# First dense stage of a graph network: where the division by the degrees stands, and who makes the low parts

### Which function is being tuned?

```python
def _mgcn_conv(x, edge_index, edge_type, rel, W_in, W_out, W_loop, b, n):
    e = edge_index.shape[1]
    half = e // 2
    m = x[src] * rel[edge_type]
    m = jnp.concatenate([m[:half] @ W_in, m[half:] @ W_out], 0)
    deg = jax.ops.segment_sum(jnp.ones((e,), x.dtype), dst, num_segments=n)
    norm = 1.0 / jnp.maximum(deg, 1.0)
    agg = jax.ops.segment_sum(m * norm[dst][:, None], dst, num_segments=n)
    return jnp.tanh(agg + x @ W_loop + b)
h = emb + res * _mgcn_conv(emb, edge_index, edge_type, rel1, W_in1, W_out1, W_loop1, b1, num_nodes)
```

### Which lines change?

In the first dense stage the two halves of the sums go into the matmuls unscaled. The node's own product goes into a PSUM bank of its own (`own`), and VectorE multiplies the sums' product by the inverse degrees and adds the own product to it (`combine`) before ScalarE's tanh, as the second dense stage does already. The degrees are clamped chunk by chunk instead of all at once. GpSimd makes the low parts of both halves. The orders of all four engines change with it.

```diff
-        own = lin if first else [s.ps(f"own{k}", [P, DC, CHUNK]) for k in range(2)]
+        own = [s.ps(f"own{k}", [P, DC, CHUNK]) for k in range(2)]
...
             def scaled_low(c, b, n, d, m):
-                low_part(pool, 1, c, b)
+                for h in range(2):
+                    low_part(pool, h, c, b)
 
             if first:
-                over_chunks(pool, (1, scaled_low), (1, previous_low), deep=DEEP)
+                over_chunks(pool, (0, scaled_low), (0, previous_low), deep=DEEP)
                 return
...
         def _(dve):
-            if first:
-
-                dve.tensor_scalar(K["deg"][:], K["deg"][:], 1.0, None, ALU.max).then_inc(clamped, 1)
-                dve.wait_ge(clamped, 1)
-
-            def scale(c, b, n, d, m):
+            def inverse(c, b, n, d, m):
+
+                dve.tensor_scalar(degrees(c), degrees(c), 1.0, None, ALU.max).then_inc(clamped, 1)
+                wait_apart(dve, clamped, c + 1, passed)
+                dve.reciprocal(degrees(c), degrees(c)).then_inc(inverted, 1)
...
+            def combine(c, b, n, d, m):
+
+                dve.wait_ge(lin_done, c + 1)
 
                 if first:
-                    dve.reciprocal(degrees(c), degrees(c)).then_inc(normed, 1)
-                    dve.wait_ge(normed, c + 1)
-                for h in range(2):
-                    dve.tensor_tensor(sums(h, c), sums(h, c), degrees(c).unsqueeze(2).to_broadcast([P, CHUNK, DC]),
-                                      ALU.mult).then_inc(scaled_done, 1)
...
+                    dve.wait_ge(inverted, c + 1)
+                    wait_past(dve, tr_done, c - 1)
+                    wait_past(dve, t_out[b], 16 * n)
+                else:
+                    wait_past(dve, h_lo, c - 1)
                 dve.tensor_tensor(h_t[:, b], lin[b][:], degrees(c).unsqueeze(1).to_broadcast([P, DC, CHUNK]),
                                   ALU.mult).then_inc(normed, 1)
                 dve.wait_ge(normed, c + 1)
                 dve.tensor_tensor(h_t[:, b], h_t[:, b], own[b][:], ALU.add).then_inc(combined, 1)
...
             if first:
-                over_chunks(dve, (3, residual), (1, scaled_low), (0, scale), (1, weights_low), deep=DEEP)
+                over_chunks(dve, (2, combine), (0, weights_low), (1, inverse), (2, residual), deep=DEEP)
...
         def _(pe):
...
-                if first:
-                    wait_past(pe, tanh_done, 2 * c - 2)
-                else:
-                    wait_past(pe, combined, c - 1)
+                wait_past(pe, combined, c - 1)
...
             if first:
-                over_chunks(pe, (0, linear), (1, to_rows), deep=DEEP)
+                over_chunks(pe, (2, to_rows), (0, linear), deep=DEEP)
...
             def scaled_high(c, b, n, d, m):
 
-                if not first:
-                    wait_past(act, lin_done, c - 1)
+                wait_past(act, lin_done, c - 1)
                 for h in range(2):
-                    if first:
-                        wait_apart(act, scaled_done, 2 * c + h + 1, act_passed)
                     act.copy(scaled[0][:, b, h], sums(h, c).rearrange("p n k -> p k n")).then_inc(scaled_hi, 1)
...
             def tanh(c, b, n, d, m):
...
+                act.wait_ge(combined, c + 1)
                 for o in range(DC):
-                    act.activation(h_t[:, b, o], lin[b][:, o, :] if first else h_t[:, b, o], ACT.Tanh,
-                                   bias=b_sb[:, o:o + 1]).then_inc(tanh_done, 1)
+                    act.activation(h_t[:, b, o], h_t[:, b, o], ACT.Tanh, bias=b_sb[:, o:o + 1]).then_inc(tanh_done, 1)
...
             if first:
-                over_chunks(act, (3, tanh), (1, first_high), (1, later_high), (1, previous_high), (4, copy_rows),
-                            (2, clear), deep=DEEP)
+                over_chunks(act, (0, scaled_high), (0, previous_high), (0, first_high), (2, tanh), (3, copy_rows),
+                            (1, clear), deep=DEEP)
```

More of the change, by code:

```diff
@@ L704, in phase_dense @@
         w_split = s.sem("w_split")
-        scaled_done = s.sem("scaled_done")
         scaled_hi = s.sem("scaled_hi")
@@ L710, in phase_dense @@
         lin_done = s.sem("lin_done")
+        normed = s.sem("normed")
+        combined = s.sem("combined")
         tanh_done = s.sem("tanh_done")
@@ L717, in phase_dense @@
             clamped = s.sem("clamped")
-            normed = s.sem("normed")
+            inverted = s.sem("inverted")
             cleared = s.sem("cleared")
@@ L737, in phase_dense @@
             x_in = [s.sem(f"x_in{k}") for k in range(DEEP)]
-            normed = s.sem("normed")
-            combined = s.sem("combined")
             centred = s.sem("centred")
@@ L885, in _, with scaled_low @@
         def _(dve):
-            if first:
-                dve.tensor_scalar(K["deg"][:], K["deg"][:], 1.0, None, ALU.max).then_inc(clamped, 1)
-                dve.wait_ge(clamped, 1)
-            def scale(c, b, n, d, m):
-                if first:
-                    dve.reciprocal(degrees(c), degrees(c)).then_inc(normed, 1)
-                    dve.wait_ge(normed, c + 1)
-                for h in range(2):
-                    dve.tensor_tensor(sums(h, c), sums(h, c), degrees(c).unsqueeze(2).to_broadcast([P, CHUNK, DC]),
-                                      ALU.mult).then_inc(scaled_done, 1)
-            def scaled_low(c, b, n, d, m):
-                low_part(dve, 0, c, b)
-                if not first:
-                    low_part(dve, 1, c, b)
+            def inverse(c, b, n, d, m):
+                dve.tensor_scalar(degrees(c), degrees(c), 1.0, None, ALU.max).then_inc(clamped, 1)
+                wait_apart(dve, clamped, c + 1, passed)
+                dve.reciprocal(degrees(c), degrees(c)).then_inc(inverted, 1)
+            def scaled_low(c, b, n, d, m):
+                for h in range(2):
+                    low_part(dve, h, c, b)
             def combine(c, b, n, d, m):
                 dve.wait_ge(lin_done, c + 1)
-                wait_past(dve, h_lo, c - 1)
+                if first:
+                    dve.wait_ge(inverted, c + 1)
[3 more added lines that the diff above has]
+                    wait_past(dve, h_lo, c - 1)
                 dve.tensor_tensor(h_t[:, b], lin[b][:], degrees(c).unsqueeze(1).to_broadcast([P, DC, CHUNK]),
@@ L968, in linear @@
                         product(pe, own[b][:, o, :], [v[:, 2, k, cols] for v in w],
-                                [v[:, b, k] for v in prev_parts], k == 0, not first and k == DC - 1)
+                                [v[:, b, k] for v in prev_parts], k == 0, k == DC - 1)
                     for h in range(2):
@@ L972, in linear @@
                             ins = product(pe, lin[b][:, o, :], [v[:, h, k, cols] for v in w],
-                                          [v[:, b, h, k] for v in scaled], not first and h == 0 and k == 0,
+                                          [v[:, b, h, k] for v in scaled], h == 0 and k == 0,
                                           h == 1 and k == DC - 1)
@@ L1014, in first_high @@
                 if isinstance(c, int) and c == 0:
-                    if first:
-                        scaled_high(c, *place)
                     act.wait_ge(w_in, 16 * (n_mat + (1 if first else 2)))
@@ L1027, in scaled_high @@
             def scaled_high(c, b, n, d, m):
-                if not first:
-                    wait_past(act, lin_done, c - 1)
+                wait_past(act, lin_done, c - 1)
                 for h in range(2):
-                    if first:
-                        wait_apart(act, scaled_done, 2 * c + h + 1, act_passed)
                     act.copy(scaled[0][:, b, h], sums(h, c).rearrange("p n k -> p k n")).then_inc(scaled_hi, 1)
-            def later_high(c, *place):
-                if not isinstance(c, int) or c > 0:
-                    scaled_high(c, *place)
             def h_high(c, b, n, d, m):
```

### What did one profiled run look like?

The page is one execution under the profiler, slowest core; times in us unless marked ns, Lnnn a source line. Parts: engine busy times, 40 slices in busy tenths (PEclk is TensorE's granted clock), DMA queues, the critical chain, the costliest instruction groups (busy, mean ns, idle before and its releaser), DMA issues. The chain is left out here.

```text
span 2895.1 us, 55633 instructions
## 1 busy us (share of the span) xinstructions
PE 2664.8 (92%) x20716; PEld 2516.5 (87%) x20716; DVE 2305.5 (80%) x3308; ACT 1874.3 (65%) x3175; POOL 1931.3 (67%) x2028
## 2 busy tenths in 40 slices
PE   2799999999999997979999999999999958859998
PEld 1699999999999996979999999999999958749998
DVE  5688888888888887978888888888888857746666
ACT  5676666666766665766766666667666636655543
POOL 3677777777777775547777777777777738843322
PEclk9999999999999998999999999999999979979999
DMA  7433333333333333343333333333333324431222
GB/s 228 139 104 106 106 106 106 106 106 106 106 106 106 106 106 102 131 147 102 105 106 107 106 106 106 105 106 106 106 106 106 106 85 132 134 113 56 65 70 68
DMA packets 163417, 313.21 MB, mean 108 GB/s; under 512 B 34381, under 2 KB 96269, under 8 KB 163189
## 3 DMA queue, kind: packets, MB, share of 16 engines
q0 software_dynamic: 79872, 218.21, 26.1%
q1 hardware_dynamic: 82389, 91.10, 9.8%
q10 hardware_dynamic: 928, 0.85, 0.1%
HBM read 264.16 MB, written 45.88 MB: 107 GB/s over the span
## 5 line engine op out<-in xcount | busy, mean ns | idle before, releaser
L609 PE MATMUL edge_rg<-edge_rel_hi,edge_hot 128*128 128x256 f32 x6656 | 1504.7, 289 | 22.2 <-DVE edge_hot L499 4.7
L609 PE MATMUL edge_rg<-edge_rel_lo,edge_hot 128*128 128x256 f32 x4992 | 1269.6, 283 | 0.0
L609 PEld LDWEIGHTS edge_rg<-edge_rel_hi,edge_hot 128*128 128x128 f32 x6656 | 1185.0, 191 | 81.1 <-DVE edge_hot L499 64.0
L432 POOL DMA_INDIRECT edge_xg<-h,src x832 | 788.8, 948 | 266.9 <-issue 224.6
L432 POOL DMA_INDIRECT edge_xg<-emb,src x832 | 789.2, 949 | 262.8 <-issue 228.2
L609 PEld LDWEIGHTS edge_rg<-edge_rel_lo,edge_hot 128*128 128x128 f32 x4992 | 956.7, 192 | 0.1
L449 ACT CAST edge_m_hi<-edge_rg 128x1024 fp32r<-128x1024 f32 x416 | 422.8, 1016 | 490.7 <-DVE edge_rg L508 490.7
L514 DVE TENSOR_TENSOR edge_m_lo<-edge_rg,edge_m_hi 128x1024 fp32r<-128x1024 f32 x416 | 509.5, 1225 | 224.0 <-ACT edge_m_hi L449 224.0
L456 ACT ACTIVATE edge_hot<-edge_typ,minus_type 128x512 fp32r<-128x512 f32 x832 | 527.0, 685 | 177.0 <-PE edge_typ L599 173.6
L499 DVE TENSOR_SCALAR edge_hot<-edge_typ,type_of 128x512 fp32r<-128x512 f32 x832 | 582.5, 742 | 7.7 <-ACT edge_hot L456 7.7
L508 DVE TENSOR_TENSOR edge_rg<-edge_xg,edge_rg 128x1024 f32<-128x1024 f32 x416 | 510.8, 1228 | 67.6 <-DMA edge_xg<-emb,src 19.9
(11 more groups left out here) (171 smaller groups left out, 3731.7 us busy)
## 6 DMA issues: line engine op xcount, KB each, us to landing
edge_xg<-emb,src POOLq DMA_INDIRECT x832, 2.8
edge_xg<-h,src POOLq DMA_INDIRECT x832, 2.8
set_x_rows<-in_x SPq DMA_DIRECT2D x25, 256.0 KB, 3.7
emb<-set_e_rows SPq DMA_DIRECT2D x25, 256.0 KB, 3.4
emb_t<-set_e_t SPq DMA_DIRECT2D x25, 256.0 KB, 2.9
dense_prev<-emb_t SPq DMA_DIRECT2D x25, 256.0 KB, 2.8
h_t<-dense_work SPq DMA_DIRECT2D x25, 256.0 KB, 2.0
h<-dense_work SPq DMA_DIRECT2D x25, 256.0 KB, 2.1
```

Source lines behind the costliest of these rows:

```text
L432: pool.indirect_dma_start(xg[:, GROUP * q + t, :], None, nodes, bass.IndirectOffsetOnAxis(ap=at, axis=0)).then_inc(gathered[q], 16)
L609: ins = pe.matmul(rg[q % 2][:, t, :], hot[:, q % 2, c, t * P:(t + 1) * P], part[:, c, :], start=(c == 0 and part is rel_hi), stop=(c == FULL))
```

### How fast was the old version?

| what | before |
|---|---|
| time, median of 3 | 2896.5 us |
| the profiled execution's own time, its span | 2896.94 us, 2895.1 us |
| busy share of the span: PE, PEld, DVE, ACT, POOL | 92%, 87%, 80%, 65%, 67% |
| mean granted TensorE clock | 0.979 |
| first instruction of the first dense stage (a weight load's issue) | 1149.48 us |
| first matmul of the stage, start of the tanh on the last chunk | 1162.81 us, 1285.15 us |
| first DMA issue of the next stage | 1291.37 us |
| issue of the first loads of `dense_prev` (four, 256 KB each), median to landing in the opening | 1151.85 us, 5.1 us |

### What was predicted before the run?

The prediction took TensorE to bound the first dense stage's steady part, unchanged over 25 chunks; 2.5 us saved at the opening and 1.4 us lost at the end made about 1.1 us less: 2895.4 us, range 2891.8 to 2900.0 us.

### Did it help?

About level: a run takes 0.25% more time than it did.

The changed kernel took 2904.5 us (median of 20 runs, 2902.17 to 2909.03) beside 2896.73 us for the kernel before (20 runs). The ratio is 1.0025 with a 95% interval of 1.0018 to 1.0032: slower by 7.8 us, outside the predicted range of 2891.8 to 2900.0 us.

| part of the stage, us | before | after | difference |
|---|---|---|---|
| first load's issue to first product | 13.33 | 10.39 | -2.94 |
| first to last product | 122.30 | 130.74 | +8.44 |
| last product to VectorE's first memset of the next stage | 6.38 | 8.10 | +1.72 |
| whole stage | 142.01 | 149.23 | +7.22 |

The account below looks back on a forecast made before the run.

Parts of the forecast that it names:

- the prediction's sum: First dense stage: nothing gained in the 25 chunks, first product 2.5 us earlier, end 1.4 us longer; net about 1.1 us less.
- that unloads an engine beside the limit: VectorE, first dense stage: two scalings and one low part off, two 0.68 us operations and a clamp on; gains nothing by itself.
- The strongest way to slower: GpSimd's three operations stretch, chain some 5.9 us, 0.25 us more a chunk, about 2901.5 us; slower by over 0.2%: chance 0.11.
- TensorE stays the limit: Steady part of the first dense stage: the new chain just fits beside TensorE's work, about 4.8 us a chunk.
- its chain: Split buffers free, ScalarE cast, two GpSimd low parts, own low part: about 5.0 us beside TensorE's 5.4 us.
- 2.5 forecast: Stage opening: weights' cast waits for own features' load at about 1156.5, first matmul near 1160.3 instead of 1162.81.
- 1.4 forecast: Stage end: the last tanh waits for the two new VectorE operations, 2 x 0.68 = 1.4 us.

Follow-up runs that it names:

- the rows copied later: Changed kernel with TensorE's products ahead of the transposes and ScalarE copying the rows of c-4 instead of c-3: 2915.71 us, ratio 1.0068 to the kernel before.

### Why was the prediction wrong?

**The main cause.** The change is slower because two VectorE operations of each chunk, the clamp of the degrees (new in the chunk loop) and the residual, have all their operands in SBUF and stand still until GpSimd's operation under way is over, and GpSimd had been given another such operation a chunk. Between 1180 and 1270 us the clamp took 0.80 us and the residual 1.16 us a chunk, beside 0.28 and 0.65 us with GpSimd idle: about 1.0 us of waiting a chunk. TensorE's transposes, and with them the products behind them, began only when the residual had ended (0.06 to 0.14 us after it in each of the 23 chunks from 1170 to 1285 us). The chunk went from 4.85 to 5.20 us, and the 25 chunks, whose change the prediction's sum had put at nothing, took 8.4 us more. With every operation and order of the change kept, but the clamp's result and the tanh's result in PSUM, the two took 0.42 and 0.65 us, and the kernel took 2892.28 us instead of 2904.5.

**Step that failed: "that unloads an engine beside the limit".** The prediction subtracted two scalings and a low part from VectorE and added two operations of 0.68 us and "a short clamp". By durations with GpSimd idle that is right. But VectorE's busy time did not fall: 93.8 us of 100 beside 95.0 before, which with the longer chunk is more per chunk (4.9 us beside 4.6). The scalings had stood partly beside GpSimd too, at 0.92 us on average, yet the residual and the low part had mostly fallen into GpSimd's 2.2 us pause of every chunk (0.74 and 0.68 us). With three operations in a row on GpSimd, that pause shrank to 1.3 us on average and lay mostly under the combine, which does not need it.

**Rival that came nearest, and where it was wrong.** The strongest way to slower was put as GpSimd's operations stretching until their chain sets the pace, at 2901.5 us. The contention between the two engines was the right one, but the other engine paid, and that the time came near 2904.5 us is in part luck: GpSimd's operations kept 1.37 and 1.29 us, and TensorE's first product began 1.0 us or more after GpSimd was done, so GpSimd's chain did not bind. Giving one of its low parts back to VectorE made the kernel 27 us slower, not faster.

**Step that failed: "TensorE stays the limit".** It was read from 19.99 us of busy time in 20. The kernel before was already held by the others: VectorE had no wait worth naming, and each chunk's first product began 0.14 us (once 0.06) after GpSimd's low part of the own features. In the timeline of the kernel before:

```profile
1225.96 1.28 POOL L845 TENSOR_TENSOR dense_prev<-dense_prev 128x512 fp32r<-128x512 f32 x1
...
1226.84 0.60 PE L982 MATMUL dense_tr<-ident,dense_work 128*128 128x128 f32 x4
1227.38 0.38 PE L140 MATMUL dense_lin<-dense_prev,dense_w 128*128 128x256 f32 x1
```

From the transposes to the first product it took 0.54 us (1227.38 - 1226.84), with no idle time listed since the listed duration covers it. Where nothing is waited for it takes 0.35 us, as in the variant with PSUM operands:

```profile
1230.06 0.60 PE L976 MATMUL dense_tr<-ident,dense_work 128*128 128x128 f32 x4
1230.41 0.36 PE L140 MATMUL dense_own<-dense_prev,dense_w 128*128 128x256 f32 x1
```

That variant ran at 4.74 us a chunk and 4.9 us faster than the kernel before, and where TensorE waited for nothing in it two chunks' transposes began 4.65 us apart (1201.68 and 1206.33 us). So the reserve of 0.4 us that the prediction gave its chain (5.0 us beside 5.4) was measured against a period that was itself not TensorE's, and with a second set of transposes at its listed 0.6 us: 4.65 and 0.35 make 5.0 us, and no reserve is left. What the change met first, though, was VectorE, not this chain.

**Steps that held.** The first product came 2.94 us earlier in the stage (2.5 forecast). The forecast named two things that no longer stand ahead of the weights' low part, the clamp of all degrees and the scaling of two chunks; only the second counted, for with the clamp alone put back at the opening the first product still came 10.89 us after the first load's issue, beside 10.39 in the change and 13.33 before. The forecast also took 1156.5 us, a figure that no row gives, for the landing of the first own features (issue and median in its table make 1156.95); their cast began at what would be 1156.03 there, which accounts for the 0.4 us by which the forecast fell short. The end became 1.72 us longer (1.4 forecast), mainly by the two operations between the last product and the last tanh. The combine's operations took 0.68 and 0.69 us.

**The clamp's place.** With the clamp of all degrees back at the opening, where VectorE in the changed kernel waits 12 us for the weights, the kernel took 2897.22 us, level with the kernel before (ratio 1.0002). The change had saved an operation where there was time to spare and paid for it where there was none.

**How the two engines wait for each other.** In the traces some VectorE operations that met a GpSimd operation under way ended a fixed time after it: the clamp 0.15 us, and the residual, the low part and, in the kernel before, the first scaling of a chunk 0.55 us; and GpSimd's low part took 1.73 us instead of 1.29 when the residual had been first. The Trainium skill, "SBUF — State Buffer", section "Who interferes with whom", says that VectorE and GpSimd share one pair of SBUF ports as an exclusive lock, and that a VectorE instruction with two SBUF inputs (where GpSimd's reads SBUF), or one in a mode that uses both ports, waits for a GpSimd instruction that was first, and the other way round. The traces agree in the waiting, in both directions; which ports an operation uses no run shows. The clamp with its result in PSUM took 0.42 us instead of 0.28 and no longer waited. The Trainium skill, "VectorE: DVE Perf Modes", section "Mode 2×_2P — use both read ports for one tensor", says that this mode, in which one tensor is read through both ports, needs its operands in SBUF; the two times fit that, but that the clamp ran in this mode no run shows.

**What stays open.** Two accounts of how the waiting became time are not wholly told apart: VectorE's own sum (5.27 us from combine to combine in the chunk shown), or the loop of products, VectorE's operations, transposes and products again over two chunks, of which the sum is the greater part. The trace of the changed kernel has both. The five combines from 1170 to 1191 us waited for no products and followed each other at 5.07 to 5.10 us: there VectorE's sum set the pace. From 1196 us every second combine waited 0.1 to 0.5 us for the products, and they lay 5.2 us apart on average: there it was the loop, with VectorE busy for 93.8 us of 100. No run shows what made one pass into the other. That the waits for GpSimd are the loss does not hang on this: both accounts contain them. Two kernels with the products ahead of the transposes were to settle it and took 2930.02 and 2915.71 us, since each brought a wait of its own: ScalarE for the transposes, then ScalarE for a load. The variant with PSUM operands also moved the tanh's result; its shorter tanh (0.47 us for 0.50) was not tried by itself.

### What carries over to other kernels?

Cost a VectorE operation whose operands all lie in SBUF by what GpSimd does at that moment, not by its duration alone. Not each of them waits (the reciprocal here did not), so lay the two timelines side by side: if its end follows a GpSimd end by a fixed distance, it waits. Work moved from VectorE to GpSimd can come back as such waits; put the operations that cannot wait into GpSimd's pauses, or give them an operand in PSUM. And take a TensorE column that is full as a sign, not a proof, of the limit: look whether each chunk's first matmul starts a fixed distance after another engine's end.

### What did the runs show of the hardware?

- The wait between the two engines is all or nothing: a VectorE operation of 128x512 with two SBUF inputs ended 0.55 us after the GpSimd operation under way, a clamp of 128x256 0.15 us after it, whether it had begun 0.3 or 1.3 us before that end (residual of 0.83 us with the clamp done once, low part of 1.85 us with one low part back on VectorE; clamps of 0.41 and 1.42 us with the rows copied later). The three-operand residual behaves like the two-operand low part.
- The reciprocal of 128x256 in SBUF took 1.75 us whether GpSimd worked beside it or not (the change, chunks in the middle and the last one), and GpSimd's low part beside it 1.29 us.
- One operand in PSUM was enough: with two SBUF operands the residual took 0.65 us without a wait and 1.16 us on average beside GpSimd, with one of them in PSUM 0.65 us every time, and GpSimd's operation beside it 1.29 us.
- GpSimd and VectorE can hold each other up in turn: with one low part moved back to VectorE the clamp took 1.17, the low part 1.13 and GpSimd's own low part 1.71 us on average, beside 0.28, 0.68 and 1.29.
